# Four extra TensorE products of constants per tile in the attention stage of a graph network

## The edit

`keep_busy(times)` makes TensorE multiply the identity by a weight matrix that has stayed in SBUF (128x128 by 128x512 float32, since K * D is 512) into the last PSUM bank, which the attention loop doesn't use. In each tile but the last it is called once after the first piece was turned back, and three times after the last piece was added. One wait on that bank stands ahead of the loop.

```diff
+            def keep_busy(times):
+
+                for _ in range(times):
+                    nc.tensor.matmul(bank[NB - 1][:, 0:K * D], ident[:, :], first_root[:, :, :].rearrange("p k d -> p (k d)"),
+                                     start=True, stop=True)
+
             def attend(i, j, b, last=False):
...
                         turn_back(b, c).then_inc(attn_turned[c], 1)
                     if c:
                         add_piece(where, i, b, c - 1)
+                    elif not last:
+                        keep_busy(1)
                     if c < PIECES and not last:
                         score_piece(i + 1, next_j, 1 - b, c)
-
+                if not last:
+                    keep_busy(3)
+
+            pe.wait_ge(evacuated[NB - 1], CREDIT + NT * L)
             for c in range(PIECES):
                 score_piece(0, 0, 0, c)
```

## The program it belongs to

```python
h = x @ Wv + bv
q = h @ wq + bq
k = h @ wk + bk
e = q[src] + k[dst]
c = jnp.where(e > 0, e, NEG_SLOPE * e)
m = jax.ops.segment_max(c, dst, num_segments=n)
ex = jnp.exp(c - m[dst])
s = jax.ops.segment_sum(ex, dst, num_segments=n)
attn = ex / s[dst]
msg = h[src] * attn[:, None]
out = jax.ops.segment_sum(msg, dst, num_segments=n)
```

## Where the time went without the edit

| | |
|---|---|
| Time, median of 3 | 4431.28 us (4429.0 to 4432.92) |
| Profiled execution | 4429.5 us, span 4427.8 us |
| TensorE busy | 3540.7 us (80%) |
| GpSimd busy | 3058.3 us (69%) |
| Gathers of the attention layer (`L594`, from `h_table`) | 787, of 950 ns |
| 3800 to 4000 us: TensorE busy, granted clock | 155.12 us, 0.84 |
| 4000 to 4200 us: TensorE busy, granted clock | 155.41 us, 0.83 |

### One profiled run, no edit

The page is one execution under the profiler, slowest core; times in us unless marked ns, Lnnn a source line. Parts: engine busy times, 40 slices in busy tenths (PEclk is TensorE's granted clock), DMA queues, the critical chain, the costliest instruction groups (busy, mean ns, idle before and its releaser), DMA issues.

```text
span 4427.8 us, 56298 instructions
## 1 busy us (share of the span) xinstructions
PE 3540.7 (80%) x12674; PEld 2440.9 (55%) x12674; DVE 1648.1 (37%) x4423; ACT 2178.9 (49%) x6033; POOL 3058.3 (69%) x3302
## 2 busy tenths in 40 slices
PE   9999989888997888888887656665665777777777
PEld 4446656655664555555554444444443666666666
DVE  4445444444442222222222212111112555555554
ACT  2334545454543444444443444434343776776766
POOL 1034777777775777777776777777776777777774
PEclk9998999999998999999998787878886888888888
DMA  6546666666664454545454444444443444444443
GB/s 216 196 174 212 216 217 216 217 213 218 208 219 158 153 163 154 161 152 163 152 163 130 118 118 118 119 118 119 117 119 98 119 119 120 120 120 120 118 118 85
DMA packets 240051, 681.47 MB, mean 154 GB/s; under 512 B 60188, under 2 KB 111988, under 8 KB 215028
## 3 DMA queue, kind: packets, MB, share of 16 engines
q0 software_dynamic: 152400, 419.03, 33.1%
q10 hardware_dynamic: 57240, 186.43, 11.4%
q1 hardware_dynamic: 30092, 72.34, 4.5%
HBM read 501.99 MB, written 175.58 MB: 153 GB/s over the span
## 4 chain that ended last, share of the span: by engine, by line
POOL 51%; issue 20%; PE 18%; ACT 5%; DVE 3%; DMA 2%; SPq 0%; ACTq 0%; DVEq 0%; POOLq 0%
POOL ring L594 51%; PE bank L1548 7%; PE sum_ps L1748 5%; ACT masks L1453 3%; PE bank L1698 2%; DMA ring<-table,code 2%; PE bank L1704 2%; ACT wide L1430 1%; PE sum_ps L1634 1%; DVE chunk_max L1194 1%; DVE wide L1118 1%; ACT stage L1469 0%; PE turn_ps L1533 0%; ACT wide L1463 0%; ACTq L1478 0%
## 5 line engine op out<-in xcount | busy, mean ns | idle before, releaser
L594 POOL DMA_INDIRECT ring<-table,code x2361 | 2238.8, 948 | 809.2 <-issue 739.4
L1634 PE MATMUL sum_ps<-ring,masks 128*128 x5292 | 1447.4, 430 | 516.9 <-SPq L723 486.8
L1634 PEld LDWEIGHTS sum_ps<-ring,masks 128*128 128x128 f32 x5292 | 1108.7, 215 | 819.9 <-issue 652.2
L1548 PE MATMUL bank<-wide,xT 128*128 128x512 f32 (+1 forms) x2744 | 1128.5, 566 | 1.4 <-ACT xT L1257 1.4
L594 POOL DMA_INDIRECT ring<-h_table,code x787 | 747.5, 950 | 265.0 <-issue 254.6
L1548 PEld LDWEIGHTS bank<-wide,xT 128*128 128x128 f32 x2744 | 519.0, 192 | 558.8 <-issue 546.6
L1359 ACT ACTIVATE masks<-node_row,local 128x128 f32<-128x128 f32 x2646 | 788.0, 387 | 25.1 <-issue 11.1
L1257 ACT ACTIVATE xT<-turn_ps 128x256 f32<-128x256 f32 x196 | 75.6, 386 | 1401.8 <-PE turn_ps L1533 1398.6
L1748 PE MATMUL sum_ps<-ring,stage 128*128 x1764 | 503.6, 434 | 38.1 <-ACT stage L1469 38.1
L1748 PEld LDWEIGHTS sum_ps<-ring,stage 128*128 128x128 f32 x1764 | 368.6, 221 | 98.5 <-issue 47.8
L810 DVE SCALAR_TENSOR_TENSOR root<-bank,loops,root 128x256 f32<-128x256 f32 x686 | 331.0, 482 | 98.4 <-ACT stage L1266 41.4
(11 more groups left out here) (218 smaller groups left out, 2049.5 us busy)
## 6 DMA issues: line engine op xcount, KB each, us to landing
table<-stage ACTq DMA_DIRECT2D x96, 1024.0 KB, 4.4
back<-table ACTq DMA_DIRECT2D x49, 1024.0 KB, 5.4
table<-stage SPq DMA_DIRECT2D x48, 1024.0 KB, 4.1
ring<-table,code POOLq DMA_INDIRECT x2361, 2.8
ring<-h_table,code POOLq DMA_INDIRECT x787, 2.8
h_table<-stage ACTq DMA_DIRECT2D x49, 130.0 KB, 2.2
back<-h_table ACTq DMA_DIRECT2D x49, 130.0 KB, 2.4
features<-xT SPq DMA_DIRECT2D x49, 128.0 KB, 4.0
```

The lines of the kernel that those rows point to most:

```text
L594: pool.indirect_dma_start(slot(c % RING, width), None, table, bass.IndirectOffsetOnAxis(ap=code[:, c:c + 1], axis=0)).then_inc(landed[n % ...
L1548: last = nc.tensor.matmul(bank[q][:, 0:width], xT[:, b, k, :], weights[:, k, 512 * q:512 * q + width], start=(k == 0), stop=(k == K - 1))
L1634: last = nc.tensor.matmul(sum_ps[b][:, 0:D], masks[:, b, s, :], at_offset(slots[s]), start=(s == 0 and l > 0), stop=(s == SLOTS - 1))
```

## Timing with the edit

New time over old: 0.9957, so close to no change.

| | before | after |
|---|---|---|
| Time, median of 8 | 4432.1 us | 4412.44 us (4410.46 to 4414.75) |
| Ratio | 1 | 0.9957, 95% interval 0.9946 to 0.9968 |
| Profiled execution, its span | 4429.5, 4427.8 us | 4417.09, 4415.4 us |
| First gather of the attention layer starts | 3397.57 us | 3399.00 us |
| From there to the last gather's end | 993.4 us | 987.8 us |

The kernel is 19.7 us faster (0.43%). In the two profiled executions the attention layer, from its first gather on, went from 1030.2 to 1016.4 us: 5.6 us fewer in the train of gathers and 8.2 us fewer behind it.

A forecast was written before the change was run, and what follows sets the result against it. With TensorE's clock held high, GpSimd's gathers were taken to bound the attention loop at 20.06 us per tile, so only lag is won. Ring waits 10.4 + tail 8 = 18 us; 4431.3 - 18 = 4413 us, range 4404 to 4436 us.

The forecast's parts named there:

- The clock wins about 2.4 us per tile: TensorE in each attention tile: products hold the clock high, net 2.4 us less, so TensorE alone runs a tile in about 18 us.
- The overrun of the three products over their wait: At a tile's end: three products, 2.8 us, fill TensorE's wait of 2.46 us and overrun it by some 0.4 us.
- The gathers then bind at 20.06 us per tile: Attention loop: GpSimd's 16.06 gathers per tile take 20.06 us and set the pace once TensorE is faster.
- the 115 us: Attention layer: TensorE's net win of 2.4 us over 48 tiles, of which little was expected to be seen.
- The forecast's 1.249 us per gather: GpSimd in the attention loop: one gather issued every 1.249 us, from (708.5 + 223.3) / 746.
- What is seen is the lag: Attention layer: only the tiles' lag behind the gathers is won, 10.4 us of ring waits and 8 us of the tail.
- 8 us for the tail: From the last gather's end to the span's end: 36.8 us falls to an estimated 29 us, so 8 us less.
- 10.4 us for the ring waits: GpSimd's waits for a free ring group in the attention loop: all 10.4 us were expected to go.
- the sum of 18 us: Whole kernel: ring waits of 10.4 us plus 8 us of the tail, taken off 4431.3 us.
- The way to the other side: Waits for gathers move onto TensorE in mid-tile and lower its clock: 4460 us; slower by over 0.2% had chance 0.11.

## Looking back

### Why the prediction was right, and where a step was off

**The cause of the 19.7 us.** TensorE stood idle twice around each start of a tile, its granted clock fell to the lower of its levels (0.50 of full speed, 1.2 GHz, from 4003 to 4007 us), and about the first third of each tile ran at it: the first eight records of the weighted sum took 3.62 us there and 1.89 us later in the same tile. Products of constants in those waits held the clock at 0.95 to 0.98 of full speed, where it had been 0.83 to 0.84. The tiles then caught up with GpSimd's gathers, and no further, so that only the lag behind the gathers was won. That this and not the changed code won the time was shown by moving the same four products to a place where TensorE doesn't wait: the eight records took 3.62 us again in one tile and 2.53 in the next, and the kernel took 4512.86 us against 4430.84 us. The Trainium skill, page "TensorE: Matmul & The Clock Gate", Part 1, says that the slow state is the default and that activity lifts it; the trace agrees, with 3.62 us behind two open waits and 1.89 us behind filled ones.

**The clock wins about 2.4 us per tile, tiles of about 18 us: right, the win a little low.** With half of the gathers left out tiles took 20.48 us without the products and 17.61 us with them, 2.87 us apart, at a granted clock of 0.83 and 1.00. The overrun of the three products over their wait was forecast as 0.4 us and is near that: the first exponential of the next tile was done at 4017.48 us, and the last product ended at 4017.82 us.

**The gathers then bind at 20.06 us per tile, so that most of the 115 us isn't seen: right, the pace 0.1 us low.** With half of the gathers left out the products were worth 139.1 us (4433.97 to 4294.86 us); with all of them 19.7 us. The chain of waits in the changed kernel is nothing but gathers from 3450 to 4340 us. The forecast's 1.249 us per gather divided 733 ordinary gaps of 0.305 us by 746 gathers, since 13 gathers had a ring wait in place of the gap. With a gap for each, a gather takes 1.254 us and a tile 20.15 us; 20.14 us were measured with the products.

**What is seen is the lag, in the tail and in the ring waits: right.** With the products in only eight tiles near the end the kernel took 4420.78 us against 4430.84 us, and the tail behind the last gather was 28.8 us, as with products everywhere (28.6 us). There the ring waits, all of them ahead of the eight tiles, stayed (10.9 us), and the train of gathers was as long as before (993.2 us, where it had been 993.4); with products everywhere it was 987.8 us.

**The terms of the sum: 8 us for the tail, 10.4 us for the ring waits.** The tail was forecast to go from 36.8 to 29 us and went to 28.6 us. The ring waits were mis-sized: the train of gathers became 5.6 us shorter, not 10.4. The total of 10.4 us was of 13 waits, and each of them stood in the place of the ordinary 0.30 us between two gathers, which stays. 13 x 0.30 is 3.9 us, so that 6.5 us were to be had. The terms that the traces show add up to 13.8 us, and the median moved by 19.7 us (14 to 24 us by the interval of the ratio); that the sum of 18 us came so near to it owes something to luck. The profiled execution of the kernel before lay 2.6 us under its median and that of the changed kernel 4.7 us over its own. The first gather of the attention layer started anywhere between 3394.7 and 3403.6 us in the profiles, in work that no version changes. The lag also differs between executions: with the products only in the last eight tiles GpSimd had waited 10.9 us for the ring by 4250 us, where the kernel before, which does the same up to there, had waited 5.1 us in its profile. Whether the other 6 us lie there isn't shown; they stay open.

**The way to the other side, mid-tile waits that lower the clock and 4460 us: the mechanism came in a few tiles, the time didn't.** In the changed kernel TensorE stood still for 3.13 us in mid-tile up to 3991.20 us, and the next eight records took 3.30 us; in at least five tiles they took 2.77 to 3.47 us. In most tiles they stayed fast, as behind a wait of 2.28 us up to 4030.33 us (1.89 us). The granted clock was 0.97 from 3450 to 4380 us, where it was 1.00 with half of the gathers left out. And where the clock did fall, the tiles had room: with only the one early product left, the clock was 0.92 to 0.93 and some tiles had slow records, and the kernel still took 4415.41 us, with the three late ones alone 4415.28 us, against 4430.85 us. A tile needs only 0.3 us of its 2.9 (20.48 against 20.15 us) to keep up with the gathers.

### What to carry to other kernels

An engine that waits in short gaps may pay for them in its clock right behind the gaps: compare one line's duration at different places of the same tile. Dummy work costs next to nothing where the engine waits anyway (0.34 us of overrun in the tile read here); where it doesn't wait, the same work made this kernel 82 us longer. Before forecasting the gain of a faster stage, divide the next limit's work by the number of tiles; if it is close to the period, as here 20.15 against 20.40 us, only the lag that has built up is to be won, and the rest waits for a faster limit. When counting waits as recoverable time, take off the gap that would stand there anyway, and count that gap in the pace of the limit.

### What the runs showed of the hardware

The granted clock fell without any single long idle time: two of 2.47 and 1.27 us with 0.63 us of work between them were enough to have 3.62 us for eight records behind them. A single 1.19 us wait behind a filled one didn't do it, nor did 2.28 us in mid-tile in one tile of the changed kernel, while in another tile the eight records behind a wait of 1.98 us took 3.47 us (from 4091.51 us). With only the early product, a wait of 3.05 us did it in one tile and one of 3.06 us in the next did not. So the length of one idle time doesn't decide.

The pace of the gathers was the same beside busier engines: in the changed kernel (710.3 + 227.6) / 747 is 1.256 us per gather, against 708.5 / 746 + 223.3 / 733, or 1.254 us, before.
